# Normalisation refined on VectorE, softmax product on GpSimd, and a new order of the first stage

### Which function is being tuned?

```python
mod = (silu(c) @ wmod).reshape(B, 6, 1, -1)
sa, ca, ga, sb, cb, gb = (mod[:, k] for k in range(6))
ga, gb = (sign(g) * maximum(abs(g), 0.25) for g in (ga, gb))
h = layernorm(x) * (1 + ca) + sa
# attn: causal conv with 4 taps, projection to softplus(B_t) and tanh(C_t), u = h @ Ws + bs,
# state = decay * state + dt * b_t * u_t ; y = c_t * state ; y @ Wo + bo
x = x + ga * attn(h)
h = layernorm(x) * (1 + cb) + sb
# ffn: scores = softmax(h @ Wr + br); per expert the scores are sorted in groups of 64,
# the groups with the largest sums keep theirs, which are normalised per token to fs
# out = sum over experts of (silu(up) * gate * fs) @ Wdown, + fs @ bdown
x = x + gb * ffn(h)
```

### Which lines change?

VectorE does the Newton step in three operations (square; variance plus epsilon, times the square; minus three, times the guess), which leaves the root times -2; the factor -0.5 goes into the modulation's scales. GpSimd does the product of exponentials and reciprocal sums that ends the softmax. Every engine's list has another order and other lags, and waits of GpSimd that only spaced its work are gone. The loads of Wup, Wgate, Wdown and the selector are issued from the sync queue between the loads of x instead of from ScalarE's queue; the weights are split at other turns, two of six pieces in the turns after the last pair's start. The preparation is cut in parts that lie in different turns, and the first pair has a semaphore of its own.

```diff
@@ -208,7 +208,7 @@
             sem(n) for n in ("den_done", "den_step", "fsn_ready", "fs_hi_ready", "fs_lo_ready", "fs2_in"))
         spilled = [sem(f"spilled{k}") for k in range(SLOTS)]
         loaded = [sem(f"loaded{k}") for k in range(2 * CH // GROUP)]
-        c_in, w_high = sem("c_in"), sem("w_high")
+        c_in, w_high, up_in, x0_in = (sem(n) for n in ("c_in", "w_high", "up_in", "x0_in"))
         rstd_ready, spo_step, bu_ready = sem("rstd_ready"), sem("spo_step"), sem("bu_ready")
         sorted_halves = sem("sorted_halves")
         whole_in, whole_ready = sem("whole_in"), sem("whole_ready")
@@ -307,11 +307,9 @@
             ops.tensor_tensor(act_lo[:, k % RING, :], act[:, k % RING, :], act_hi[:, k % RING, :],
                               ALU.subtract).then_inc(done, 1)
 
-        def pieces_of(i):
-
-            if not isinstance(i, int) or i > 3:
-                return range(0)
-            return range(2 * i, 2 * i + 2) if i < 2 else range(i + 2, i + 3)
+        def piece_at(t):
+
+            return {3: [0], 4: [1], 6: [2], 7: [3], PAIRS + 1: [4], PAIRS + 2: [5]}.get(t, []) if isinstance(t, int) else []
 
         def weight_piece(i):
 
@@ -330,22 +328,35 @@
             def load_pair(i):
                 for h in range(2):
                     sp_eng.dma_start(pair_cols(xres, i)[:, h * L:(h + 1) * L].rearrange("p (s d) -> p s d", d=D),
-                                     x_view[bass.ds(i, 1), h].rearrange("a p s d -> (a p) s d")).then_inc(x_in, 16)
+                                     x_view[bass.ds(i, 1), h].rearrange("a p s d -> (a p) s d")
+                                     ).then_inc(x0_in if isinstance(i, int) and i == 0 else x_in, 16)
 
             load_pair(0)
             for dst, src in ((par[:], params), (wp_sb[:], Wp), (ws_sb, Ws)):
                 sp_eng.dma_start(dst, src).then_inc(par_in, 16)
+            load_pair(1)
             for dst, src in ((bo_rows, bo.partition_broadcast(B)), (wo_half[0:N, 0, :], Wo), (wo_half[N:P, 1, :], Wo)):
                 sp_eng.dma_start(dst, src).then_inc(params_in, 16)
             sp_eng.wait_ge(x_in, 32)
-            load_pair(1)
+            load_pair(2)
             for dst, src in ((wr_sb[:], Wr), (br_in, br.partition_broadcast(3)), (bd_a[0:E, :], bdown), (bd_b[E:P, :], bdown)):
                 sp_eng.dma_start(dst, src).then_inc(params_in, 16)
             sp_eng.wait_ge(x_in, 64)
-            load_pair(2)
+            load_pair(3)
+            sp_eng.dma_start(sort_a[:, 0:CH * P], Wup).then_inc(up_in, 16)
+            sp_eng.wait_ge(x_in, 96)
+            load_pair(4)
+            sp_eng.dma_start(sort_a[:, CH * P:2 * CH * P], Wgate).then_inc(w_in, 16)
+            for n, k in enumerate(WHOLE):
+                sp_eng.dma_start(sort_b[:, 3 * n * P:3 * (n + 1) * P], Wdown[:, (k - 3) * P:k * P]).then_inc(w_in, 16)
+            sp_eng.wait_ge(x_in, 128)
+            load_pair(5)
+            sp_eng.dma_start(sel[:], sel_const).then_inc(w_in, 16)
             sp_eng.dma_start(later, consts[:, HEAD + TRIALS + P:]).then_inc(later_in, 16)
-            with sp_eng.Fori(3, PAIRS) as i:
-                sp_eng.wait_ge(x_in, 32 * i)
+            for n, k in enumerate(WHOLE):
+                sp_eng.dma_start(down_w[:, n * P:(n + 1) * P], Wdown[:, k * P:(k + 1) * P]).then_inc(whole_in, 16)
+            with sp_eng.Fori(6, PAIRS) as i:
+                sp_eng.wait_ge(x_in, 32 * (i - 1))
                 load_pair(i)
 
             def spill(i):
@@ -410,29 +421,14 @@
                 zeros.then_wait(nc.gpsimd.memset(t, 0.0))
             zeros.then_wait(nc.gpsimd.memset(ones_half[:], 1.0))
             zeros.then_wait(nc.gpsimd.memset(ones_three, 1.0))
-            def newton(i):
-
-                some = both_norms(i)
-                wait_stats(pool, i)
-                steps = Chain(pool, norm_step, i * 5)
-                guess, square, v, half, out_r = (rstd[:, some, k, :] for k in range(1, 6))
-                shape = [P, some.stop - some.start, TILES]
-                steps.add(nc.gpsimd.tensor_tensor(v, mv[:, some, :, 1], eps_c.unsqueeze(2).to_broadcast(shape), ALU.add))
-                pool.wait_ge(guess_ready, i + 1)
-                steps.then_wait(nc.gpsimd.tensor_tensor(square, guess, guess, ALU.mult))
-                steps.add(nc.gpsimd.tensor_tensor(half, guess, half_c.unsqueeze(2).to_broadcast(shape), ALU.mult))
-                steps.then_wait(nc.gpsimd.tensor_tensor(square, square, v, ALU.mult))
-                steps.then_wait(nc.gpsimd.tensor_tensor(square, square, three_c.unsqueeze(2).to_broadcast(shape), ALU.add))
-                nc.gpsimd.tensor_tensor(out_r, square, half, ALU.mult).then_inc(rstd_ready, 1)
-
             def scan_input(i):
 
                 pool.wait_ge(psum_taken, i + 1)
                 pool.wait_ge(gate_step, 2 * i + 2)
                 wait_pairs(pool, scan_step, i)
 
-                pool.wait_ge(rstd_ready, i + 3)
                 wait_pairs(pool, split_done, i - 2)
+                wait_pairs(pool, sc_ready, i - 3)
                 for h in range(2):
                     cut, rows = slice(h * L, (h + 1) * L), slice(h * N, (h + 1) * N)
                     nc.gpsimd.tensor_tensor(spo[rows, :], ln_all[0:N, cut], pair_cols(over, i % 2)[:, cut],
@@ -443,15 +439,18 @@
             def split(i):
 
                 pool.wait_ge(h2_ready, i + 1)
-
-                pool.wait_ge(xn_ready[0], min(i + 6, PAIRS) if isinstance(i, int) else i + 6)
-                pool.wait_ge(xn_ready[1], min(i + 2, PAIRS) if isinstance(i, int) else i + 2)
                 nc.gpsimd.tensor_copy(pair_cols(h2_hi, i), h2[:]).then_inc(split_step, 1)
                 pool.wait_ge(split_step, i + 1)
                 nc.gpsimd.tensor_tensor(pair_cols(h2_lo, i), h2[:], pair_cols(h2_hi, i),
                                         ALU.subtract).then_inc(split_done, 1)
 
-            run_pairs(pool, ((split, 7), (scan_input, 4), (newton, 1, BEHIND)))
+            def softmax(i):
+                pool.wait_ge(sm_step, i + 1)
+                wait_pairs(pool, tr4_done, i)
+                nc.gpsimd.tensor_tensor(sc[:], exl[:], smx[:, 2, :].unsqueeze(2).to_broadcast([P, TILES, E]),
+                                        ALU.mult).then_inc(sc_ready, 1)
+
+            run_pairs(pool, ((scan_input, 3), (split, 5), (softmax, 6)))
 
             def gate_up(i):
 
@@ -480,11 +479,12 @@
             dve.wait_ge(cT_done, 1)
             V.tensor_copy(cT[:], bank[0][:, 0:B]).then_inc(cT_copied, 1)
 
+            setup = Chain(dve, setup_step)
+
             def prepare(i):
 
                 if not isinstance(i, int) or i > 0:
                     return
-                setup = Chain(dve, setup_step)
                 dve.wait_ge(par_in, 48)
                 V.tensor_scalar(ssm[:, 4:6], ssm_in[:, 1:3], CLAMP, None, ALU.min).then_inc(ssm_step, 1)
                 setup.add(V.tensor_scalar(ssm[:, 6:8], ssm_in[:, 1:3], CLAMP, 0.0, ALU.subtract, ALU.max))
@@ -493,15 +493,21 @@
                     setup.add(V.tensor_scalar(wtap[:, k, :], wp_sb[:], conv_sb[:, k:k + 1], None, ALU.mult))
                 dve.wait_ge(mod_done, 1)
                 setup.then_wait(V.tensor_copy(mod[:], bank[1][:, 0:6 * B].rearrange("p (m b) -> p m b", b=B)))
-                gains, scales = mod[:, 2:6:3, :], mod[:, 1:5:3, :]
+                scales = mod[:, 1:5:3, :]
+                V.tensor_scalar(scales, scales, 1.0, -0.5, ALU.add, ALU.mult).then_inc(prep_done, 1)
+
+            def prepare_scan(i):
+
+                if not isinstance(i, int) or i > 0:
+                    return
+                gains = mod[:, 2:6:3, :]
                 mag, sign = (tmp6[:, k, :].rearrange("p (m b) -> p m b", b=B) for k in range(2))
-                setup.add(V.tensor_scalar(scales, scales, 1.0, None, ALU.add))
                 setup.add(V.tensor_scalar(sign, gains, 0.0, 2.0, ALU.is_ge, ALU.mult))
                 setup.then_wait(V.scalar_tensor_tensor(mag, gains, -1.0, gains, ALU.mult, ALU.max))
                 dve.wait_ge(biasp_done, 1)
                 setup.add(V.tensor_tensor(bias_p[:, 0:1], bank[2][:, 0:1], cols[:, 1:2], ALU.add))
                 setup.then_wait(V.tensor_scalar(mag, mag, 0.25, None, ALU.max))
-                V.tensor_scalar(bias_p[:, 1:2], bias_p[:, 0:1], CLAMP, None, ALU.subtract).then_inc(prep_done, 1)
+                setup.add(V.tensor_scalar(bias_p[:, 1:2], bias_p[:, 0:1], CLAMP, None, ALU.subtract))
                 setup.then_wait(V.scalar_tensor_tensor(gains, sign, -1.0, mag, ALU.add, ALU.mult))
                 setup.add(V.tensor_scalar(mod[:, 5, :], mod[:, 5, :], 1.0 / W_SCALE, None, ALU.mult))
                 dve.wait_ge(ssm_done, 2)
@@ -511,11 +517,13 @@
                 setup.then_wait(V.tensor_scalar(ssm[:, 15:16], ssm[:, 14:15], -1.0, 1.0, ALU.mult, ALU.add))
                 V.tensor_scalar(decay_row[:], decay_row[:], ssm[:, 15:16], None, ALU.add).then_inc(prep_done, 1)
 
+            gain_chain = Chain(dve, row_step)
+
             def gain_rows(i):
 
```

(66 more changed lines are left out.)

### What did one profiled run look like?

The page is one execution under the profiler, slowest core; times in us unless marked ns, Lnnn a source line. Parts: engine busy times, 40 slices in busy tenths (PEclk is TensorE's granted clock), DMA queues, the critical chain, the costliest instruction groups (busy, mean ns, idle before and its releaser), DMA issues.

```text
span 927.8 us, 15239 instructions
## 1 busy us (share of the span) xinstructions
PE 747.0 (81%) x3342; PEld 365.5 (39%) x3342; DVE 809.8 (87%) x1322; ACT 592.1 (64%) x1106; POOL 651.6 (70%) x659
## 2 busy tenths in 40 slices
PE   2778888789999999999999900001599999999998
PEld 1335454444444444444444400001245444454543
DVE  4798888769999999999999997997788888888874
ACT  2558788769999999999999900000345454455543
POOL 1246566749999999999999900000388888888986
PEclk9989999869999999999999955555799999999999
DMA  7210000005445444544544406600278898989840
GB/s 258 80 57 1 0 0 0 0 24 205 203 203 204 203 203 203 203 203 203 204 202 202 202 27 173 279 1 0 90 255 289 279 308 272 282 285 301 268 145 23
DMA packets 61664, 151.77 MB, mean 164 GB/s; under 512 B 6406, under 2 KB 27974, under 8 KB 61126
## 3 DMA queue, kind: packets, MB, share of 16 engines
q1 hardware_dynamic: 51062, 143.11, 42.9%
q10 hardware_dynamic: 10576, 8.38, 2.8%
HBM read 76.23 MB, written 71.30 MB: 159 GB/s over the span
## 4 chain that ended last, share of the span: by engine, by line
DVE 54%; PE 29%; POOL 8%; issue 4%; DMA 2%; ACT 1%; POOLq 1%; ACTq 0%; DVEq 0%; SPq 0%
DVE sort_a L688 9%; DVE high_banks L693 8%; DVE high_banks L691 8%; DVE sort_a L689 8%; PE low_banks L1284 6%; PE high_banks L1256 6%; PE high_banks L1261 4%; PE high_banks L1263 4%; PE high_banks L1262 4%; DVE sort_c L599 2%; POOL s_scan L438 2%; POOL h_lo L451 2%; DVE high_banks L699 1%; DVE high_banks L701 1%; DVE sort_a L696 1%
## 5 line engine op out<-in xcount | busy, mean ns | idle before, releaser
L307 POOL TENSOR_TENSOR sort_b<-sort_a,sort_b 128x512 f16<-128x512 f32 x192 | 226.9, 1211 | 160.6 <-ACT sort_b L1051 158.5
L463 POOL TENSOR_TENSOR h_ring<-h_ring,s_scan 128x512 f32<-128x512 f32 x256 | 325.7, 1279 | 15.0 <-ACT h_ring L1023 8.9
L1051 ACT ACTIVATE sort_b<-sort_a 128x512 f16<-128x512 f32 x192 | 113.9, 624 | 134.8 <-DVE sort_a L893 119.3
L1023 ACT ACTIVATE h_ring<-low_banks,par 128x512 f32<-128x512 f32 x256 | 175.8, 687 | 1.2 <-PE low_banks L1186 0.6
L1017 ACT ACTIVATE s_scan<-low_banks,par 128x512 f32<-128x512 f32 x256 | 175.8, 687 | 1.0
L1284 PE MATMUL low_banks<-sort_c,sel 128*128 (+1 forms) x256 | 97.8, 385 | 11.8 <-DVE sort_a L893 6.1
L1184 PE MATMUL low_banks<-h_hi,up_hi 128*128 (+1 forms) x256 | 97.5, 381 | 0.7 <-ACT scores L999 0.7
L1185 PE MATMUL low_banks<-h_lo,up_hi 128*128 (+1 forms) x256 | 97.5, 381 | 0.0
L1186 PE MATMUL low_banks<-h_hi,up_lo 128*128 (+1 forms) x256 | 97.5, 381 | 0.0
L1184 PE MATMUL low_banks<-h_hi,gate_hi 128*128 (+1 forms) x256 | 97.5, 381 | 0.0
L1185 PE MATMUL low_banks<-h_lo,gate_hi 128*128 (+1 forms) x256 | 97.5, 381 | 0.0
(11 more groups left out here) (240 smaller groups left out, 1365.7 us busy)
## 6 DMA issues: line engine op xcount, KB each, us to landing
gated_up<-h_ring SPq DMA_DIRECT2D x128, 512.0 KB, 2.6
h_ring<-gated_up SPq DMA_DIRECT2D x32, 512.0 KB, 4.3
h_hi<-gated_up SPq DMA_DIRECT2D x32, 512.0 KB, 4.6
h_lo<-gated_up SPq DMA_DIRECT2D x32, 512.0 KB, 4.8
xres<-in_x SPq DMA_DIRECT2D x32, 128.0 KB, 2.2
up_hi<-gated_up SPq DMA_DIRECT2D x8, 512.0 KB, 4.4
up_lo<-gated_up SPq DMA_DIRECT2D x8, 512.0 KB, 5.5
gate_hi<-gated_up SPq DMA_DIRECT2D x8, 512.0 KB, 5.7
```

The lines of the kernel that those rows point to most:

```text
L307: ops.tensor_tensor(act_lo[:, k % RING, :], act[:, k % RING, :], act_hi[:, k % RING, :], ALU.subtract).then_inc(done, 1)
L463: nc.gpsimd.tensor_tensor(h, h, silu_up[:, k % 4, :], ALU.mult).then_inc(gated_up, 1)
L1023: A(h_ring[:, q % SLOTS, (k % GROUP) * PT:(k % GROUP + 1) * PT], bank[2 + k % 2][:], ACT.Identity, bias=bgate_c[:, k:k + 1], scale=1.0 / W ...
```

### How fast was the old version?

| | |
|---|---|
| median of 3 runs | 931.43 us (929.06 to 933.33) |
| profiled execution | 929.66 us, its span 927.8 us |
| VectorE busy | 809.8 us (87%) |
| TensorE busy | 747.0 us (81%) |
| GpSimd busy | 651.6 us (70%) |
| ScalarE busy | 592.1 us (64%) |

### Did it help?

Run time went down by 0.62%.

| | before | after |
|---|---|---|
| median | 932.43 us (6 runs, 929.06 to 933.33) | 925.07 us (6 runs, 923.56 to 925.81) |
| span of the profiled execution | 927.8 us | 923.8 us |
| first expert product starts | 197.8 us | 193.9 us |
| VectorE, GpSimd busy | 809.8, 651.6 us | 821.9, 633.9 us |

The ratio is 0.9938, its 95% interval 0.9923 to 0.9952: the kernel is 0.5 to 0.8% faster, 7.4 us by the medians. The forecast was 912 us, 19.5 us less, with 903 as the low end and 921 as the high end. So the direction holds and the size does not. Behind the first expert product the two profiled executions take the same time (927.8 - 197.8 = 730.0 us, 923.8 - 193.9 = 729.9 us), so all is decided in the first stage. The profiled pair shows 4.0 us of the gain; the ratio above is from all runs.

A forecast was written before the change was run, and what follows sets the result against it. The first stage's turn was taken as a loop of latencies over a microsecond above its busiest engine. Opening 7 us plus steady turns 12.5 us gave 19.5 us; 931.4 - 19.5 = 912 us, range 903 to 921.

The forecast's parts named there:

- an earlier opening: Start of the first stage: first projection near 13 us instead of 24.81, 11 to 12 us earlier, 7 us net.
- steady turns: First stage's pipeline: root's trip to GpSimd leaves the loop, 8.5 instead of 9.33 us a turn, about 12.5 us gained.
- the drain: End of the first stage, engines half idle: left as it is, added weight pieces offset by shorter lags.
- VectorE's preparation: First turns: row and weight preparation still to be done fills them and takes back part of the 11 to 12 us.
- that sum: VectorE's steady turn: 8.16 us of work, less the 0.76 us product, plus 0.6 us of tiny operations, keeps 8.0 us.
- The rival outcome of the forecast: First stage: GpSimd's product and VectorE's refinement close a tighter loop, turns 10.4 us, total about 940 us; slower 0.03.

### Why the forecast had the direction right and the size wrong

The forecast was 912 us from three terms: 7 us net from an earlier opening, 12.5 us from steady turns of 8.5 instead of 9.33 us, nothing from the drain. Measured were 925.07 us against 932.43 us, a ratio of 0.9938 (0.9923 to 0.9952).

**The main cause.** The kernel gained what an earlier start of the first projection gave it, 9.3 us, less what the first turns took back (5.2 us by pair 8). It did not gain in the steady turns what the forecast counted on, because VectorE's and GpSimd's operations held each other: 1.19 us of every steady turn of 8.83 us were two VectorE operations made long by a GpSimd operation beside them.

**The net gain came in the opening.** In the profiles the first projection moved from 24.81 to 15.29 us. I had expected 13 us, so the step was right in kind and 2.3 us too good in size. On the chain of work, VectorE's preparation and the statistics of the next pair (10.50 to 13.76 us) and ScalarE's root guess for that pair (13.79 us), which stands ahead of the affine step in its list, lie between the first normalisation and the first affine step (14.24 us). With the loads of the expert weights issued from ScalarE's queue again, and all else as changed, the first projection came 4.9 us later, the first expert product came the same 4.9 us later, and the kernel took 929.63 us, as long as the kernel before (929.77 us; ratio 0.9994, 0.9979 to 1.0008). So that delay was carried through the whole stage undiminished, and without this part of the opening the rest of the change is worth nothing that can be measured.

**How much of the opening is given back.** I allowed 4 to 5 us for VectorE's preparation in the first turns and counted 7 us net. The lead of 9.3 us at the first clamp is 5.1 us three pairs later and 4.0 us at pair 8: 5.2 us went back, near what I had allowed, and the net was 4.0 us. But a part of it was not preparation as such. Four of the twelve small operations on the router's rows took 0.66 to 1.18 us instead of about 0.2 us, beside GpSimd's scan inputs and split. Moved to a place in the turn where GpSimd is idle, they were short, two turns together took 23.70 instead of 25.33 us and the kernel 922.45 us.

**The steady turn is where the forecast failed.** I reckoned VectorE's work as 8.16 us less the 0.76 us softmax product plus 0.6 us of small operations, 8.0 us, and put the turn at 8.5 us for 15 turns, 12.5 us in all. The step that failed is that sum: it treats the busy times of two engines as independent. VectorE was then busy 8.64 us of a turn of 8.83 us (24.47 of 25 us). Of this, 1.19 us is waiting: the output product takes 1.20 instead of 0.42 us beside GpSimd's subtraction for the low half, and the first operation of the refinement 0.57 instead of 0.16 us beside the softmax product that had just been moved to GpSimd. Without these holds VectorE's work is 7.45 us, less than the 8.0 us of the sum; it is the holds that were put at nothing. The profile books them as busy time of the held instruction, with no semaphore wait to be seen.

The sum had a held time in it already. The 0.76 us that I took for the price of the softmax product is its median in the kernel before, where GpSimd's scan input ran beside it; its minimum there is 0.43 us. So the move relieved VectorE of 0.43 us of work, and the rest of the 0.76 us was a hold like those that the changed kernel shows at other operations. (The forecast's 0.85 x 15 should be 0.83 x 15; that changes nothing.)

The runs show the holds from both sides. With the subtraction replaced by a memset that reads nothing (which leaves out the low half of h2), the turn fell to 7.88 us, with TensorE busy 24.91 and VectorE 24.34 of 25 us, and the kernel took 914.71 us, ratio 0.9842 (0.9816 to 0.9868). By that ratio it is 14.7 us under the kernel before (0.0158 x 930), against 5.8 us (0.0062 x 932) with the subtraction: this one operation of GpSimd stands for most of what was missing from the 19.5 us, though a part of the difference is a stretch at a lower clock that this run did not have. With the subtraction done twice, though GpSimd had 3.5 us free in each turn, the turn grew by 0.92 us to 9.75 us, 0.91 us of it in two small VectorE operations, and the kernel took 937.51 us (one execution).

The Trainium skill, "SBUF — State Buffer", section "Who interferes with whom", states the rule behind this: VectorE and GpSimd share one pair of SBUF ports as an exclusive lock; a VectorE instruction with two SBUF inputs contends with a GpSimd instruction that reads SBUF and not with one that only writes, and copies, casts and tensor_scalar can contend when they run in a two-port mode. The traces agree: the scan (two SBUF inputs) took 0.66 us beside the memset and 1.65 us beside the subtraction, and VectorE's statistics, with one input, took 0.28 us each with GpSimd's scan input beside them. A 3x64 cast took 1.18 instead of 0.18 us beside the subtraction, which fits; in which mode it ran no trace shows.

**What the two moves are worth by themselves.** Neither gave what I took it for. With the refinement back on GpSimd the turn was 8.55 us and the kernel 922.72 us, ratio 0.9922 (0.9896 to 0.9947), which overlaps the changed kernel's: the refinement on VectorE gained nothing. Its wait of 0.35 us for GpSimd was replaced by a hold of 0.41 us, and with it on VectorE the subtraction lies beside the output product. With the softmax product back on VectorE the turn was 9.18 us and the kernel 928.82 us, ratio 0.9978 (0.9964 to 0.9992): this move does help, 0.35 us a turn, in the changed order. It only offsets losses elsewhere, as the run with the loads moved back shows.

**The range of the steady turns was too wide as well.** The 12.5 us were counted over 15 turns. A turn of 8.83 us holds only from pair 8 to pair 13. Before that, turns carry weight pieces and run up to 10.35 us long, and one projection ran in part at the lower clock:

```profile
84.88 1.31 DVE L633 TENSOR_TENSOR_SCAN state<-decay_row,bu 128x256 f32<-128x256 f32 x1
...
86.22 0.65 DVE L639 SCALAR_TENSOR_TENSOR y<-s_scan,state 128x256 f32<-128x256 f32 x1
...
87.12 0.39 PE L1158 MATMUL low_banks<-sort_b 96*128 96x512 bf16 x1 [1.40 <-DVE y L639]
...
91.32 5.48 PE L1148 MATMUL low_banks<-hT,wtap 128*128 128x512 f32 x8
```

From 90 to 94 us the granted clock was 0.50, the lower of its two levels (1.2 GHz), and these eight matmuls took 5.48 instead of 3.70 us. Before it fell, TensorE had waited 1.40 us for the output product, with the scan (1.31 us) and the output product (0.65 us) both held. Over 75 to 100 us the granted clock was 0.86 after the change and 1.00 before. In all, the lead grew by 1.7 us from pair 8 to pair 15, not by 12.5 us over the stage.

**The drain** was put at nothing and cost 1.8 us. From the last clamp to the first expert product it is 26.9 instead of 25.0 us. The clamp runs at lag 2 now and the scores are still kept at lag 7, so one more turn follows the last clamp, and two weight pieces lie there; no run separates the two.

**The rival outcome of the forecast**, a tighter loop with turns of 10.4 us and 940 us in all, did not come about: VectorE waited for no semaphore in the steady turn. What stretched the turn were holds between two engines, not a dependency.

**What stays open.** Why the ratio of all runs gives 4.5 to 7.2 us while the two profiled executions differ by 4.0 us isn't settled; the kernel before varies by 4 us from run to run. What the stretch at the lower clock cost by itself was not measured. An order of the three engines in which the subtraction always lies under VectorE's statistics was not tried.

### What carries over to other kernels?

Before moving work between VectorE and GpSimd, list VectorE's operations that read two tiles from SBUF (and its small SBUF-to-SBUF copies, casts and scalings, of which some were held here) and GpSimd's that read SBUF, and lay the lists side by side in time. GpSimd's should fall under VectorE's statistics (0.28 us each beside a scan input, as without one) or its operations with an input in PSUM (the residual sum took 675 to 692 ns, the clamp 747 to 751 ns, in all 16 executions); where they fall under the others, the times add. Look in the profile at the maximum and the median of a line beside its minimum: an instruction of fixed shape with 424/1194/1204 ns was held here, though the engine is called busy, and 426/760/829 ns in the kernel before would have told it ahead of the change. And ask first what a wait at the very start is worth: a delay of 4.9 us there, from loads issued by ScalarE, reached the end whole, while the re-ordered engines gave 1.7 us from pair 8 on.

### What did the hardware show that I had not expected?

An operation on 8 elements a partition, 0.15 us when free, took up to 1.11 us beside a GpSimd subtraction, so the smallness of an operation doesn't protect it. The subtraction is made longer too: 1.16 us in every turn before, where it lay beside the statistics, and 1.39 us in the median after, where the scan had started ahead of it. A memset of GpSimd (0.53 us for 128x512 fp16) ran beside a VectorE scan with neither of them longer. And the two engines' holds shift from one instruction to another as the order changes (output product 1.20 us; scan 1.65 us; both under 0.9 us), which made a move that I had expected to cost 0.4 to 1.0 us a turn (the refinement back to GpSimd) shorten it by 0.28 us.
